# GpSimd makes two of the eight B products of a selective-scan layer, C is replicated ahead of a projection, and TensorE's filler products are set anew

## The chip, the cores and the metric

The kernel runs on one Trainium2 chip, as one program on 8 NeuronCores. Each core has five engines that work side by side, each through its own queue in program order: TensorE (PE, matrix products into PSUM), VectorE (DVE), ScalarE (ACT), GpSimd (POOL, which reads and writes SBUF only) and SyncE (SP, which issues DMAs). Engines wait for one another by semaphores. An instruction that waits holds up everything behind it on its engine. The metric is the device time of the slowest core in microseconds (us), the median of several runs.

## What is computed

The reference is two layers, each a Mamba-like selective scan (cross attention's place) and a mixture of experts, on x of shape (4, 256, 256). The part that the change touches is the scan of the first layer, for 256 channels, 16 states and 256 positions:

```python
u = silu(conv(in_proj(ctx)) + conv_b)
dt_lo, B, C = split(x_proj @ u)                 # 8, 16 and 16 rows
delta = softplus(dt_proj @ dt_lo + dt_b)
state_t = state_{t-1} * exp(delta_t * A) + (delta_t * u_t) * B_t
y_t = sum_n state_t[n] * C_t[n]
x = x + tanh(g) * (y + D * u) * silu(layernorm(x))
```

After it come a mixture of 14 experts (two chosen, all computed as dense products) with a shared expert, then the same pair of layers with other weights. The second layer's scan depends on the context alone, so its projections and its dt are computed early, among the first layer's scan units.

## The kernel before

Each pair of cores has one of four batches. A core computes the whole first layer (256 tokens) and its own 128 tokens of the second layer's experts.

**The scan in units.** Channels lie on the 128 partitions (two halves h), and the 16 states are worked in 8 units g = 0 to 7 of two states. One unit is a tile of 128 x 1024 numbers (2 halves, 2 states, 256 positions), in one of `STATES = 5` slots of the tile `state`. The steps of a unit are:

- `brep` g (TensorE, L958): replicates the two rows of B from `bstack` onto all partitions, into the PSUM bank `ps_b` (g even) or `ps_x` (g odd). It waits until the unit that used the bank before, g-2, has been multiplied (semaphore `dbu_done`).
- `crep` g (TensorE, L958): the same with C, always into bank `ps_out1`, after `ccopy` g-1.
- `ccopy` g (ScalarE, L724): copies it to `c_now`, which has two slots. It waits until GpSimd has finished `cmul` g-2.
- `decay` g (ScalarE, L825): four exponentials into `ps_decay`, two slots, after `scan` g-2.
- `bmul` g (VectorE, L1465): `state` = delta*u times B, reading B from PSUM. From g = 5 on it waits for `sum` g-5, whose slot it takes.
- `scan` g (VectorE, L1478; the last in two halves, L1473 and L1475): the recurrence.
- `cmul` g (GpSimd, L579): `state` times `c_now`.
- `sum` g (TensorE, L986, two fp32 products against the identity): adds the unit up in bank `ps_out0`. Ahead of `sum` 0 stands one such product for D*u (L969, `skip`). It waits for `dt_taken`, since `ps_out0` first holds two results for the second layer.

**The second layer's early steps.** `prep` is `proj(1)` on TensorE (L925, bank `ps_out0`) and then, on ScalarE, three copies out of it (`xdt`, `bstack`, `rest`). `dt` is `dt(1)` on TensorE (L935, also `ps_out0`) and on ScalarE an absolute value and a copy of it (L770, L724), after which `dt_taken` is given.

**The order** is one list that `order()` writes. Every engine walks it and issues its own kinds of step, so that a step's place in the list is its place in the queue of its engine. `keep_warm(bank, n)` issues n bf16 products of zeros (L942) whose result nobody uses: they occupy TensorE. There are three such groups before the scan: 6 ahead of `in_proj(0)` (L918), 6 ahead of `in_proj(1)`, 3 ahead of `proj(0)`.

## Time and profile before

| | us |
|---|---|
| device time, median of 3 runs | 157.47 (156.7 to 157.5) |
| the profiled execution, device time | 157.59 |
| its span on the slowest core, core 3 | 155.7 |
| spans of the 8 cores | 153.5 to 155.7 |
| busy: PE, DVE, ACT, POOL | 136.1, 126.0, 90.2, 81.3 |

The span runs from a core's first instruction to its last; 1.9 us of the device time lie around it. All rows below are of core 3, unless a group says otherwise. In a row of the timeline, the first number is the start in us from the span's start, the second the duration, and a bracket at the end is the idle time before it with what ended it. `ps_out` stands for both banks, `ps_out0` and `ps_out1`. PEld rows (weight loads, beside the products) are left aside. PEclk is TensorE's granted clock, 1.00 for 2.4 GHz and 0.50 for 1.2 GHz.

### The profile page before, as it was taken

How to read it: one execution, taken by the hardware profiler on the slowest of the kernel's cores; microseconds unless marked ns; L12 is line 12 of the kernel's file. 1: busy time of each engine (PE TensorE's matmuls, PEld its weight loads, DVE VectorE, ACT ScalarE, POOL GpSimd, SP SyncE). 2: the span in 40 equal slices, each digit the busy share in tenths (PEclk: the TensorE clock that was granted, in tenths of full speed). 3: DMA queues.
4: the chain of work that ended last, by engine and by line, in shares of the span. 5: the costliest groups of instructions: out<-in, count | busy, mean ns of one | idle time of the engine just before them, and what ended most of it. 6: DMA issues, size and time to landing. Idle time of an engine off the chain costs nothing.

```text
span 155.7 us, 2129 instructions; the slowest of 8 cores (153.5 to 155.7 us)
## 1 busy us (share of the span) xinstructions
PE 136.1 (87%) x545; PEld 80.9 (52%) x545; DVE 126.0 (81%) x301; ACT 90.2 (58%) x205; POOL 81.3 (52%) x67
## 2 busy tenths in 40 slices
PE   6894657996768589989999999999999998999993
PEld 1462433352324254545655656556556744888892
DVE  0289999989999879999989989998963883678562
ACT  3247999779873023657596596695844421264540
POOL 3002176757775460064698799979969111036420
PEclk9999655599999999999999999999999999999999
DMA  4799999999000006999402202111021000000000
GB/s 120 163 279 330 326 242 303 324 348 307 11 0 0 0 0 195 274 277 352 118 4 69 65 5 67 24 44 72 0 67 67 2 0 0 4 0 2 0 0 34
DMA packets 7355, 17.50 MB, mean 112 GB/s; under 512 B 1072, under 2 KB 1840, under 8 KB 7344
## 3 DMA queue, kind: packets, MB, share of 16 engines
q1 hardware_dynamic: 7200, 17.24, 36.5%
q10 hardware_dynamic: 144, 0.13, 0.3%
q8 instruction: 4, 0.07, 0.2%
q14 instruction: 7, 0.06, 0.1%
HBM read 17.24 MB, written 0.13 MB: 112 GB/s over the span
## 4 chain that ended last, share of the span: by engine, by line
PE 63%; DVE 16%; ACT 7%; issue 7%; DMA 2%; POOL 2%; DVEq 0%; POOLq 0%
PE ps_gu L1069 24%; PE ps_out L1101 15%; PE ps_out L986 4%; PE ps_t L1083 4%; DMA ctx_t<-ctx_in 2%; PE ps_out L942 2%; DVE state L1478 2%; PE ps_gu L918 2%; PE ps_b L942 2%; PE ps_b L1069 2%; ACT ps_decay L825 2%; POOL state L579 2%; DVE hid L1451 1%; PE ps_b L958 1%; PE ps_out L969 1%
## 5 line engine op out<-in xcount | busy, mean ns | idle before, releaser
L1069 PE MATMUL ps_gu<-wide_raw,xn_next 128*128 128x512 f32 x88 | 42.0, 599 | 0.5 <-ACT xn_next L724 0.5
L643 POOL TENSOR_TENSOR wide_hl<-wide_raw,wide_hl 128x1024 fp32r<-128x1024 f32 x9 | 21.3, 2363 | 9.9 <-ACT wide_hl L724 9.9
L903 ACT ACTIVATE th<-ps_gu 128x256 f32<-128x256 f32 x29 | 11.1, 384 | 23.8 <-PE ps_gu L1069 23.8
L579 POOL TENSOR_TENSOR state<-state,c_now 128x1024 f32<-128x1024 f32 (+1 forms) x9 | 17.9, 1994 | 8.5 <-DVE state L1478 8.5
L1101 PE MATMUL ps_out<-down_w,hid_t 128*128 128x256 f32 x88 | 22.3, 380 | 0.0
L1069 PEld LDWEIGHTS ps_gu<-wide_raw,xn_next 128*128 128x128 f32 x88 | 15.7, 190 | 11.7 <-issue 10.5
L1490 DVE TENSOR_TENSOR_SCAN state<-ps_x,state 128x512 f32<-128x512 f32 x16 | 19.6, 1224 | 0.6
L1451 DVE SCALAR_TENSOR_TENSOR hid<-ps_gu,cw,th 128x128 f32<-128x128 f32 (+11 forms) x63 | 18.3, 335 | 0.9
L650 POOL TENSOR_TENSOR down_lo<-down_w,down_hi 128x512 fp32r<-128x512 f32 x9 | 11.5, 1281 | 12.5 <-ACT down_hi L724 12.5
L1531 DVE SCALAR_TENSOR_TENSOR th<-th,ps_gu 128x256 f32<-128x256 f32 x29 | 12.0, 413 | 6.4 <-ACT th L903 5.9
L986 PE MATMUL ps_out<-state,const 128*128 128x512 f32 x24 | 12.9, 666 | 3.6 <-POOL state L579 3.6
L1478 DVE TENSOR_TENSOR_SCAN state<-ps_decay,state 128x1024 f32<-128x1024 f32 x7 | 16.0, 2283 | 0.0
L1101 PEld LDWEIGHTS ps_out<-down_w,hid_t 128*128 128x128 f32 x88 | 15.2, 190 | 1.2
L810 ACT ACTIVATE ps_x<-delta,a_neg 128x255 f32<-128x255 f32 x32 | 13.9, 471 | 1.2 <-DVE state L1490 1.2
L825 ACT ACTIVATE ps_decay<-delta,a_neg 128x255 f32<-128x255 f32 x32 | 13.3, 468 | 0.9 <-DVE state L1478 0.9
L685 POOL TENSOR_TENSOR state<-state,c_now 128x512 f32<-128x512 f32 x7 | 8.9, 1274 | 5.7 <-DVE state L1490 5.7
L1083 PEld LDWEIGHTS ps_t<-const,hid 128*128 128x128 f32 x54 | 6.7, 140 | 9.4 <-issue 8.0
L1083 PE MATMUL ps_t<-const,hid 128*128 128x128 f32 x54 | 10.4, 274 | 1.0 <-issue 0.9
L1485 DVE TENSOR_TENSOR state<-du,ps_b 128x512 f32<-128x512 f32 x16 | 10.8, 677 | 0.0
L724 ACT ACTIVATE hid_t<-ps_t 128x256 f32<-128x256 f32 x22 | 8.4, 382 | 4.2 <-PE ps_t L1083 2.9
L724 ACT ACTIVATE wide_hl<-wide_raw 128x1024 fp32r<-128x1024 f32 x9 | 9.4, 1046 | 0.0
L986 PEld LDWEIGHTS ps_out<-state,const 128*128 128x128 f32 x24 | 4.7, 213 | 8.9 <-issue 4.5
(194 smaller groups left out, 239.3 us busy)
## 6 DMA issues: line engine op xcount, KB each, us to landing
wide_raw<-wide_in SPq DMA_DIRECT2D x20, 512.0 KB, 11.3
down_w<-down_in SPq DMA_DIRECT2D x20, 256.0 KB, 13.0
pack<-pack_in SPq DMA_DIRECT2D x2, 273.0 KB, 6.4
conv_w<-conv_in SPq DMA_DIRECT2D x2, 133.0 KB, 4.1
x<-x_in SPq DMA_DIRECT2D x1, 256.0 KB, 3.5
ctx_t<-ctx_in ACTq DMA_DIRECT2D x1, 129.5 KB, 3.8
ctx_t<-ctx_in SPq DMA_DIRECT2D x1, 129.5 KB, 5.5
out<-x_own SPq DMA_DIRECT2D x1, 128.0 KB, 1.7
```

The source lines that it names most:

```text
L579: return ops.tensor_tensor(states, states, c.broadcast_to([P, halves.stop - halves.start, 2, L]), ALU.mult)
L643: nc.gpsimd.tensor_tensor(wide_hl[:, j, 0], wide_raw[:, j, 0], wide_hl[:, j, 1].bitcast(F32), ALU.subtract).then_inc(wide_lo_done, 1)
L724: return nc.scalar.activation(to, src, ACT.Identity)
L810: ins = nc.scalar.activation(ps_x[:, i * L + 1:(i + 1) * L], delta[:, 1, h, 1:L], ACT.Exp, scale=a_neg[:, 1, n:n + 1])
L825: ins = nc.scalar.activation(ps_decay[g % 2][:, o + 1:o + L], delta[:, 0, h, 1:L], ACT.Exp, scale=a_neg[:, 0, n:n + 1])
L986: mm = pe.matmul(ps_out[0][:], ident, unit(g)[:, :, i], start=False, stop=False)
L1069: mm = pe.matmul(gu_bank(arg)[:], xn, w, start=(i == 0), stop=(i == len(prods) - 1))
L1083: mm = pe.transpose(hid_bank(arg)[:, blk * P:(blk + 1) * P], hid[:, arg % HIDS, blk * P:(blk + 1) * P], ident)
L1101: mm = pe.matmul(ps_out[t][:, 0:D], left[:, arg % 2, blk], right[:, blk * D:(blk + 1) * D], start=(j == 0 and k == blk == 0), stop=(j == N ...
L1451: ins = nc.vector.scalar_tensor_tensor(out=hid[:, i % HIDS, f0:f1], in0=gu_bank(i)[:, PIECE + f0:PIECE + f1], scalar=cw[y][:, t, e:e + 1], ...
L1478: nc.vector.tensor_tensor_scan(s, a[:], s, 0.0, ALU.mult, ALU.add).then_inc(scan_done, 1)
L1490: nc.vector.tensor_tensor_scan(s, ps_x[:], s, 0.0, ALU.mult, ALU.add).then_inc(scan_done, 1)
```

## The change

1. `bmul` 2 and `bmul` 5 (`POOL_UNITS`) are issued by GpSimd instead of VectorE. GpSimd can't read PSUM, so ScalarE first copies the replicated B to SBUF (`b_copy`, tile `b_now`).
2. The order of the first units is rewritten: `brep` 2, its copy and `decay` 1 go ahead of `prep`. `crep` 2 and `brep` 5, with `ccopy` 2, `b_copy` 5 and `decay` 3, go ahead of `dt`.
3. The fillers: 8, 3 and 1 ahead of `in_proj(0)`, `in_proj(1)` and `proj(0)` instead of 6, 6 and 3, and two new groups, 10 behind `dt(0)` and 6 ahead of `proj(1)`.
4. GpSimd computes the two inverse standard deviations (L664) after `bmul` 2.

```diff
--- before.py
+++ after.py
@@ -80,6 +80,8 @@
 LAST_UNIT = NQ - 1
+POOL_UNITS = (2, 5)
+
 HIDDEN_LAG, TURN_LAG, DOWN_LAG = (0, 1), (2, 3), (3, 4)
 HIDDEN_AT = {0: (0,), 1: (), 2: (), 3: (1,), 4: (2,), 5: (3, 4)}
@@ -125,25 +127,32 @@
     o = []
-    o.extend([("brep", 0), ("brep", 1), ("crep", 0), ("decay", 0), ("prep", 1), ("bmul", 0)])
+    o.extend([("brep", 0), ("brep", 1), ("crep", 0), ("decay", 0), ("bmul", 0), ("brep", 2), ("b_copy", 2),
+              ("decay", 1), ("ccopy", 0), ("prep", 1), ("bmul", 1), ("brep", 3), ("brep", 4)])
     for g in range(NQ):
-        o.append(("ccopy", g))
-        if g + 1 < NQ:
-            o.extend([("decay", g + 1), ("bmul", g + 1)])
+        if 0 < g < NQ - 1 and g + 1 not in POOL_UNITS:
+            o.append(("bmul", g + 1))
         if g in LATE_AT and LATE_AT[g] != "dt":
             o.append((LATE_AT[g], 1))
         o.append(("scan", g))
         if g == GATE_UNIT:
             o.append(("factors", 0))
-        if g + 2 < NQ:
-            o.append(("brep", g + 2))
+        if g == 0:
+            o.append(("bmul", POOL_UNITS[0]))
+        o.append(("cmul", g))
+        if g == 2:
+            o.append(("bmul", POOL_UNITS[1]))
+        if g + 1 < NQ and g != 1:
+            o.extend([("crep", g + 1), ("ccopy", g + 1)])
+        if g + 2 < NQ and g != 1:
+            o.append(("decay", g + 2))
         if LATE_AT.get(g) == "dt":
-            o.append(("dt", 1))
-        o.append(("cmul", g))
-        if g + 1 < NQ:
-            o.append(("crep", g + 1))
+            o.extend([("crep", g + 2), ("ccopy", g + 2), ("brep", POOL_UNITS[1]), ("b_copy", POOL_UNITS[1]),
+                      ("decay", g + 3), ("dt", 1)])
         if g >= 1:
             o.append(("sum", g - 1))
+        if g in (3, 4):
+            o.append(("brep", g + 3))
     o.extend([("late", 0), ("sum", NQ - 1)])
     o.extend([("gate", 0), ("rest", 1), ("turn_y", 0), ("renorm", 0), ("turn_x", 0), ("x_parts", 0)])
     o.append(("skip", 1))
@@ -283,6 +292,7 @@
+        b_now = sb("b_now", [P, 2 * L])
@@ -398,6 +408,8 @@
+        b_copied = sem("b_copied")
+        dbu_by_pool = sem("dbu_by_pool")
@@ -508,6 +520,18 @@
             return NQ + NH * (g - NQ) + h
+        def pool_units(g):
+
+            return sum(1 for n in POOL_UNITS if n <= g)
+
+        def units_by_vector(g):
+
+            return g + 1 - pool_units(g)
+
+        def half_units_by_vector(g, h):
+
+            return halves_done(g, h) - len(POOL_UNITS)
+
         def turn_bank(t):
             return (ps_x, ps_t)[t]
@@ -672,8 +696,6 @@
             pool.wait_ge(du_ready, 1)
             pool.wait_ge(b_split, 1)
             weigh_u(0)
-            for t in range(NH):
-                inverse_std(Z_NORM[0] + t)
             def cmul_own(g):
@@ -692,8 +714,23 @@
                     pool.wait_ge(acc_done, g - NQ)
                     nc.gpsimd.tensor_tensor(acc[:], acc[:], own, ALU.add).then_inc(acc_done, 1)
+            def bmul(g):
+
+                b = b_now[:].rearrange("p (i l) -> p i l", i=2)
+                pool.wait_ge(du_ready, 1)
+                pool.wait_ge(b_copied, pool_units(g))
+                if g >= STATES:
+                    pool.wait_ge(*state_read(g - STATES))
+                nc.gpsimd.tensor_tensor(unit(g), du[:, 0].unsqueeze(2).broadcast_to([P, NH, 2, L]),
+                                        b.unsqueeze(1).broadcast_to([P, NH, 2, L]), ALU.mult).then_inc(dbu_by_pool, 1)
+
             for what, arg in steps:
-                if what == "cmul":
+                if what == "bmul" and arg in POOL_UNITS:
+                    bmul(arg)
+                    if arg == POOL_UNITS[0]:
+                        for t in range(NH):
+                            inverse_std(Z_NORM[0] + t)
+                elif what == "cmul":
                     if arg < NQ:
                         whole = slice(0, NH)
                         parts = {LAST_UNIT - 1: (slice(0, 1), slice(1, NH)), LAST_UNIT: (slice(0, 1),)}.get(arg, (whole,))
@@ -834,6 +871,11 @@
                     if arg >= 2:
                         wait_weighted(act, arg - 2)
                     copy(c_now[:, arg % 2, 0:cols], c_bank(arg)).then_inc(c_copied, 1)
+                elif what == "b_copy":
+                    act.wait_ge(brep_psum, arg + 1)
+                    if arg > POOL_UNITS[0]:
+                        act.wait_ge(dbu_by_pool, pool_units(arg) - 1)
+                    copy(b_now[:], b_bank(arg)[:]).then_inc(b_copied, 1)
                 elif what == "decay":
                     decays(arg)
                 elif what == "half_decay":
@@ -942,13 +984,14 @@
                     pe.matmul(bank[:], idle[:, 0:P], idle[:], start=True, stop=True)
             pe.wait_ge(idle_set, 1)
-            keep_warm(ps_out[1], 6)
+            keep_warm(ps_out[1], 8)
             in_proj(0)
-            keep_warm(ps_out[1], 6)
+            keep_warm(ps_out[1], 3)
             in_proj(1)
-            keep_warm(ps_out[1], 3)
+            keep_warm(ps_out[1], 1)
             proj(0)
             dt(0)
+            keep_warm(ps_out[1], 10)
             def rep(bank, g, first, part, done):
@@ -1005,7 +1048,12 @@
                     if arg == 0:
                         pe.wait_ge(sel_s, 16)
-                    wait(pe, dbu_done, arg - 1 if arg < NQ else halves_done(arg, 0))
+                    if arg >= NQ:
+                        pe.wait_ge(dbu_done, half_units_by_vector(arg, 0))
+                    elif arg - 2 in POOL_UNITS:
+                        pe.wait_ge(b_copied, pool_units(arg - 2))
+                    elif arg >= 2:
+                        pe.wait_ge(dbu_done, units_by_vector(arg - 2))
                     rep(b_bank(arg), arg, 0, slice(0, L), brep_psum)
                 elif what == "crep":
@@ -1021,6 +1069,7 @@
                 elif what == "sum":
                     add_up(arg)
                 elif what == "prep":
+                    keep_warm(ps_out[0], 6)
                     proj(1)
                 elif what == "dt":
                     dt(1)
@@ -1455,7 +1504,7 @@
                 ins.then_inc(hid_done, 1)
             for what, arg in steps:
-                if what == "bmul":
+                if what == "bmul" and arg not in POOL_UNITS:
                     dve.wait_ge(du_ready, 1)
                     dve.wait_ge(brep_psum, arg + 1)
@@ -1465,7 +1514,10 @@
                     nc.vector.tensor_tensor(unit(arg), du[:, 0].unsqueeze(2).broadcast_to([P, NH, 2, L]),
                                             b.unsqueeze(1).broadcast_to([P, NH, 2, L]), ALU.mult).then_inc(dbu_done, 1)
                 elif what == "scan":
-                    dve.wait_ge(dbu_done, arg + 1)
+                    if arg in POOL_UNITS:
+                        dve.wait_ge(dbu_by_pool, pool_units(arg))
+                    else:
+                        dve.wait_ge(dbu_done, units_by_vector(arg))
                     dve.wait_ge(decay_ready, arg + 1)
                     s, a = state[:, arg % STATES], ps_decay[arg % 2]
                     if arg == LAST_UNIT:
@@ -1484,7 +1536,7 @@
                     b = b_bank(g)[:].rearrange("p (i l) -> p i l", i=2)
                     nc.vector.tensor_tensor(unit(g)[:, h], du[:, 1, h].unsqueeze(1).broadcast_to([P, 2, L]), b,
                                             ALU.mult).then_inc(dbu_done, 1)
-                    dve.wait_ge(dbu_done, halves_done(g, h) + 1)
+                    dve.wait_ge(dbu_done, half_units_by_vector(g, h) + 1)
                     dve.wait_ge(decay_ready, halves_done(g, h) + 1)
                     s = state[:, g % STATES, h * 2 * L:(h + 1) * 2 * L]
                     nc.vector.tensor_tensor_scan(s, ps_x[:], s, 0.0, ALU.mult, ALU.add).then_inc(scan_done, 1)
```

How it stands on the engines. First TensorE's queue from `proj(1)` (`ps_out0<-u`) or the group ahead of it to the first sum: `ps_b` and `ps_x` from `bstack` are `brep`, `ps_out1` from `bstack` is `crep`, `ps_out0<-xdt` is `dt(1)`, the rows with `skip` and `state` are D*u and `sum` 0. Before:

```order
L925 MATMUL ps_out0<-u,pack1 128x256 x2
L958 MATMUL ps_b<-bstack,sel 128x256 x2
L935 MATMUL ps_out0<-xdt,pack1 128x256 x2
L958 MATMUL ps_out1<-bstack,sel 128x256 x2
L958 MATMUL ps_x<-bstack,sel 128x256 x2
L958 MATMUL ps_out1<-bstack,sel 128x256 x2
L969 MATMUL ps_out0<-skip,const 128x512
L986 MATMUL ps_out0<-state,const 128x512 x2
L958 MATMUL ps_b<-bstack,sel 128x256 x2
L958 MATMUL ps_out1<-bstack,sel 128x256 x2
```

Now:

```order
L1001 MATMUL ps_b<-bstack,sel 128x256 x2
L984 MATMUL ps_out0<-idle 128x512 x6
L967 MATMUL ps_out0<-u,pack1 128x256 x2
L1001 MATMUL ps_x<-bstack,sel 128x256 x2
L1001 MATMUL ps_b<-bstack,sel 128x256 x2
L1001 MATMUL ps_out1<-bstack,sel 128x256 x4
L1001 MATMUL ps_x<-bstack,sel 128x256 x2
L977 MATMUL ps_out0<-xdt,pack1 128x256 x2
L1012 MATMUL ps_out0<-skip,const 128x512
L1029 MATMUL ps_out0<-state,const 128x512 x2
L1001 MATMUL ps_out1<-bstack,sel 128x256 x2
```

`dt(1)` stood behind `brep` 2. Now it stands behind `brep` 2 (first row), six fillers, `proj(1)`, `brep` 3 and 4, `crep` 1 and 2 (the row of four) and `brep` 5, and `brep` 5 waits for VectorE's `bmul` 3, which reads the same bank. D*u and `sum` 0 follow `dt(1)` at once, and `crep` 3 follows `sum` 0, as it did.

Next ScalarE's queue from the last step of `prep` (`gate_f`) on: `c_now` rows are `ccopy`, `ps_decay` rows decays, and the two `sp_w<-ps_out0` rows give `dt_taken`. Before:

```order
L849 ACTIVATE gate_f<-row 128x4
L724 ACTIVATE c_now<-ps_out1 128x512
L825 ACTIVATE ps_decay1<-delta,a_neg 128x255 x4
L770 ACTIVATE sp_w<-ps_out0 128x512
L724 ACTIVATE sp_w<-ps_out0 128x512
L724 ACTIVATE c_now<-ps_out1 128x512
L825 ACTIVATE ps_decay0<-delta,a_neg 128x255 x4
L724 ACTIVATE c_now<-ps_out1 128x512
```

Now:

```order
L891 ACTIVATE gate_f<-row 128x4
L761 ACTIVATE c_now<-ps_out1 128x512
L862 ACTIVATE ps_decay0<-delta,a_neg 128x255 x4
L761 ACTIVATE c_now<-ps_out1 128x512
L761 ACTIVATE b_now<-ps_x 128x512
L862 ACTIVATE ps_decay1<-delta,a_neg 128x255 x4
L807 ACTIVATE sp_w<-ps_out0 128x512
L761 ACTIVATE sp_w<-ps_out0 128x512
L811 ACTIVATE sp_w<-sp_w 128x512
L761 ACTIVATE c_now<-ps_out1 128x512
```

The two dt steps stood behind `ccopy` 0 and `decay` 1; now they stand behind `ccopy` 1, `decay` 2, `ccopy` 2 (which waits for GpSimd's `cmul` 0), the new copy of B for unit 5 and `decay` 3. `ccopy` 3 and `decay` 4 follow them, behind the exponential of dt.

On GpSimd `bmul` 2 stands between the products with D (`skip`) and the two inverse deviations, ahead of `cmul` 0, and `bmul` 5 behind `cmul` 2, with a wait for the first sum.

## Rows read from the trace of the kernel before

**Rows 1.** busy time by stretch, behind the scan; PEclk is the granted clock

```profile
core 3: us, PE busy (x) PEld busy (x) DVE busy (x) ACT busy (x) POOL busy (x), PEclk, DMA share, GB/s
...
54.00:98.00 44.00, 42.07 (x163) 24.02 (x164) 40.55 (x106) 27.30 (x65) 27.55 (x19) 1.00 0.42 126
```

**Rows 2.** the same columns, before and in the scan

```profile
13.65:17.07 3.42, 0.96 (x7) 0.51 (x6) 3.20 (x14) 3.18 (x6) 1.37 (x2) 1.00 1.02 331
...
27.30:30.70 3.40, 3.40 (x6) 1.31 (x5) 3.40 (x6) 2.74 (x7) 2.36 (x1) 0.50 1.02 323
30.70:51.00 20.30, 15.54 (x52) 7.05 (x50) 19.10 (x18) 14.26 (x27) 13.15 (x7) 1.00 0.40 135
```

**Rows 3.** the same columns on core 4, one stretch

```profile
18.07:21.48 3.41, 1.52 (x7) 0.79 (x6) 3.41 (x3) 3.34 (x11) 2.85 (x4) 1.00 0.99 307
```

**Rows 4.** VectorE's groups, 19 to 50 us: busy us, mean ns | idle before

```profile
L1478 DVE TENSOR_TENSOR_SCAN state<-ps_decay,state 128x1024 f32<-128x1024 f32 x7 | 16.0, 2283 | 0.0
L1465 DVE TENSOR_TENSOR state<-du,ps_b 128x1024 f32<-128x1024 f32 x4 | 4.8, 1208 | 0.8 <-PE ps_b L958 0.8
```

**Rows 5.** timeline, VectorE: bmul 0, scans 0 and 1, bmul 4, scan 4

```profile
19.45 1.22 DVE L1465 TENSOR_TENSOR state<-du,ps_b 128x1024 f32<-128x1024 f32 x1
...
21.72 2.28 DVE L1478 TENSOR_TENSOR_SCAN state<-ps_decay,state 128x1024 f32<-128x1024 f32 x1
...
25.03 2.28 DVE L1478 TENSOR_TENSOR_SCAN state<-ps_decay,state 128x1024 f32<-128x1024 f32 x1
...
31.58 1.22 DVE L1465 TENSOR_TENSOR state<-du,ps_b 128x1024 f32<-128x1024 f32 x1 [0.77 <-PE ps_b L958]
...
36.03 2.28 DVE L1478 TENSOR_TENSOR_SCAN state<-ps_decay,state 128x1024 f32<-128x1024 f32 x1
```

**Rows 6.** timeline, ScalarE: tap, xdt, ccopy 0, dt copy, decay 3, ccopy 3

```profile
10.23 0.56 ACT L750 ACTIVATE xc<-ps_gu,conv_half 128x256 f32<-128x256 f32 x1 [0.38 <-PE ps_gu L918]
...
20.95 0.36 ACT L724 ACTIVATE xdt<-ps_out 8x256 f32<-8x256 f32 x1
...
22.23 0.60 ACT L724 ACTIVATE c_now<-ps_out 128x512 f32<-128x512 f32 x1
...
24.80 0.59 ACT L724 ACTIVATE sp_w<-ps_out 128x512 f32<-128x512 f32 x1
...
27.82 1.67 ACT L825 ACTIVATE ps_decay<-delta,a_neg 128x255 f32<-128x255 f32 x4
...
31.73 0.60 ACT L724 ACTIVATE c_now<-ps_out 128x512 f32<-128x512 f32 x1 [1.68 <-PE ps_out L958]
```

**Rows 7.** timeline, GpSimd: D*u, inverse deviations, cmul 0

```profile
19.52 1.82 POOL L658 TENSOR_SCALAR skip<-u,pack 128x256 f32<-128x256 f32 x2 [3.45 <-DVE du L1168]
...
21.30 1.09 POOL L664 TENSOR_TENSOR rstd<-rstd,minus_half 128x1 f32<-128x1 f32 x2
...
24.15 2.35 POOL L579 TENSOR_TENSOR state<-state,c_now 128x1024 f32<-128x1024 f32 x1 [1.76 <-DVE state L1478]
```

**Rows 8.** timeline, TensorE: brep 2, skip product, sum 1

```profile
20.82 0.58 PE L958 MATMUL ps_b<-bstack,sel 128*128 128x256 bf16 x2 [0.95 <-DVE state L1465]
...
26.33 1.91 PE L969 MATMUL ps_out<-skip,const 128*128 128x512 f32 x2
...
31.52 1.88 PE L986 MATMUL ps_out<-state,const 128*128 128x512 f32 x4
```

**Rows 9.** timeline, TensorE: 6 fillers, in_proj(0), 6 fillers, proj(1)

```profile
1.30 2.74 PE L942 MATMUL ps_out<-idle 128*128 128x512 bf16 x6 [1.30 <-POOL idle L632]
...
4.65 2.06 PE L918 MATMUL ps_gu<-ctx_t,conv_w 128*128 128x259 f32 x4 [0.60 <-DMA ctx_t<-ctx_in]
...
6.51 2.76 PE L942 MATMUL ps_out<-idle 128*128 128x512 bf16 x6
...
17.82 2.04 PE L925 MATMUL ps_out<-u,pack 128*128 128x256 f32 x4 [0.87 <-DVE u L1124]
```

**Rows 10.** timeline, TensorE of core 6: its in_proj(0)

```profile
3.93 2.07 PE L918 MATMUL ps_gu<-ctx_t,conv_w 128*128 128x259 f32 x4
```

## The prediction

> **What bounds the kernel now.** I read the spans of the cores first, then busy time by stretch, then VectorE's groups and the timeline of the scan, engine by engine. The reader should see three things.
>
> First, behind the scan TensorE does 42.07 us of work in 44 [rows 1]. The change touches nothing there, and all of it starts from what the scan gives, so a scan that ends a microsecond later or earlier moves the end by as much.
>
> Second, in the scan VectorE is the bound. A unit costs a product (1208 ns) and a scan (2283 ns), and these groups wait only once, 0.8 us [rows 4]. They overlap a little: scan 1 starts 3.31 us behind scan 0 (25.03 - 21.72). From the start of `bmul` 0 (19.45) bmul 0 to 1 and to scan 0 take 2.27 us, so a product is worth 1.13 and a scan 2.20 of the queue's time [rows 5]. The one wait, 0.77 us ahead of `bmul` 4, is for `brep` 4 [rows 5].
>
> Third, why TensorE was late there: its clock was 0.50 until 30.7 [rows 2]. In 13.65 to 17.07 it worked 0.96 us of 3.42 at 1.00, and behind that the clock was down; it came back only after a stretch in which TensorE worked 3.40 of 3.40 us [rows 2]. On core 4 it fell after 1.52 of 3.41 [rows 3]. Prices at either clock: an fp32 product of 512 columns is 1.88/2 = 0.94 at 1.00 (I use 0.86 back to back, as the sum of four rows, two products, ends 1.72 later plus a tail of some 0.16), and 1.91 at 0.50 (1.71 plus the tail) [rows 8]. A filler is 2.74 us for six, 0.427 each, at 0.50, and half that at 1.00 [rows 9].
>
> **The change, part by part.** Times are in the frame of core 3 before; `bmul` 4 and everything else of that trace keep their places there.
>
> *What VectorE saves.* Two products at 1.13: 2.26 us, both ahead of scan 4. If the 0.77 went too, scan 4 would start at 36.03 - 2.26 - 0.77 = 33.0 instead of 36.03. From scan 4 on VectorE does the same in both kernels (products 6 and 7, scans 4 to 7), so the start of scan 4 carries the whole difference.
>
> *GpSimd.* D*u ends at 21.3. `bmul` 2 needs `brep` 2 (20.82, 0.58 long) and ScalarE's copy (0.6), so it starts near 22.0. Its price isn't in the trace: I bound it by `cmul`, 2.35 for the same 128 x 1024 and two SBUF inputs [rows 7], from above, and by VectorE's 1.2 [rows 4] from below; it is the same engine and shape as `cmul`, so 2.35. Then the deviations, 1.09: `cmul` 0 runs 25.4 to 27.8 instead of 24.15 to 26.5 [rows 7]. Were the product at the lower bound, `cmul` 0 would end 1.1 earlier.
>
> *ScalarE.* `ccopy` 2 waits for `cmul` 0, so it starts at 27.85. Behind it stand `b_copy` 5 and `decay` 3. Their lengths are 0.59 and 1.67 [rows 6]; with an overlap of 0.1 between neighbours, near VectorE's 0.08 (1.22 - 1.14), I take 0.48 and 1.60 of the queue. The dt copies start at 27.85 + 0.48 + 0.48 + 1.60 = 30.4 and end at 31.5. Before, the second ended at 24.80 + 0.59 = 25.4 [rows 6]. So `dt_taken` comes 6.1 us later. This is what the move of `dt` costs, and its queue neighbours decide it: `dt(1)` itself runs near 27.6, behind `brep` 5, which waits for `bmul` 3 (26.1 + 1.2 = 27.3).
>
> *TensorE behind it.* D*u, `sum` 0 and then `crep` 3 stand behind `dt_taken`. GpSimd's `bmul` 5 waits for `sum` 0 as well, but `crep` 3 is what ends last: `ccopy` 3, `decay` 4, scan 4. At 1.00: 31.55 + 0.86 + 1.72 + 0.22 (`crep`) = 34.35, + 0.1 + 0.5 + 1.67 = 36.65, so scan 4 at 36.7, 0.7 later than 36.03. At 0.50: 31.55 + 1.71 + 3.42 + 0.43 = 37.1, + 0.1 + 0.5 + 1.67 = 39.4, 3.4 later. VectorE would stand idle from 33.2 on.
>
> *Which clock.* Between the end of `crep` 1 near 24.5 and `dt_taken` at 31.5 TensorE has two replications and `dt(1)`, about 1.5 us of work in 7. That is less than what it had ahead of either fall, 0.96 of 3.42 and 1.52 of 3.41 [rows 2, 3], once a whole such stretch lies in it. So I take 0.50. It comes back only when `sum` 0 and its neighbours have kept TensorE busy.
>
> *The fillers.* The new 6 ahead of `proj(1)` stand behind `brep` 2, which waits for `bmul` 0. Ahead of them TensorE has only three replications and then nothing until 20.8, so on some cores the clock is down for them. `proj(1)` then ends at 21.4 + 2.56 + 2.04 [rows 9] = 26.0; at 1.00 at 21.2 + 1.28 + 1.02 = 23.5, when ScalarE is still busy until 24.1 (copy of B from 21.4, `decay` 1, `ccopy` 0). Behind it come three copies and `gate_f` (22.23 - 20.95 = 1.28 [rows 6]). Early: 25.4, and `decay` 2 is done at 27.5, in time for scan 2. Late: `ccopy` 1 at 27.4, `decay` 2 done at 29.6, scan 2 2.2 late, and `ccopy` 2 at 29.5 instead of 27.85, which moves the whole chain above by 1.6. The eight cores differ in when the clock falls, and the slowest counts, so I add 0.5 of the 1.6. The 10 fillers behind `dt(0)` cost nothing: 2.1 to 4.3 us, done before `bmul` 0 needs the two B banks.
>
> *The start.* Eight fillers at 0.50 end at 1.30 + 8 x 0.427 = 4.72, so `in_proj(0)` starts there: +0.07 on core 3 (4.65), +0.8 on core 6 (3.93) [rows 9, 10]. With 3 fillers instead of the 6 that ran 6.51 to 9.27, `in_proj(1)` can start 1.28 earlier, more than the 0.38 that ScalarE waited for it ahead of the first tap (the first step of the second layer's convolution) [rows 6]. With the overlap of 0.1 core 3 gains 0.48, less the 0.07: 0.4. The other cores had no such wait and lose up to 0.8, but they were 0.9 us or more ahead. So -0.4 on the slowest.
>
> **Sum:** +3.4 + 0.5 - 0.4 = +3.5. The profiled execution took 157.59, 0.12 over the median of 157.47: 161.1 against the profile, 161.0 against the median.
>
> **Rivals.**
> - *The clock stays up through the second sum.* Sum: +0.7 - 0.4 = +0.3, 157.8, no change. For it: the 16 new fillers are between the places where the clock fell. The page "TensorE: Matmul & The Clock Gate" of the Trainium skill, section "Why this matters for your kernels", says that throughput drops are avoided by leaving no long idle gaps between bursts of products; by it such fillers would hold the clock, if they stood in the gaps, and the trace agrees that it falls behind little work (0.96 of 3.42). Against it: none stands between 24.5 and 31.5. Chance 0.10.
> - *Faster: the dt steps don't hold the sums.* If `dt_taken` came by 28 (GpSimd's product and ScalarE's queue both much shorter than the rows say), `sum` 0 would be done by about 31 and scan 4 could start at 33.0 to 35: -1.4 to -3.4 with the start, about 155.2. It decides once `dt_taken` is below about 30 at clock 1.00. For it: VectorE is the bound and does 2.26 us less. Against: the row order on ScalarE gives 31.5 with no free term but `bmul` 2. Chance 0.06.
> - *Slower still: both low.* `proj(1)` late by the clock and the sums at 0.50: scan 4 at 41.0, +5.0 - 0.4 = +4.6, 162.1. It ends beyond that only if the clock is down behind `sum` 0 as well. Chance 0.14, with a tail to 163.
>
> **Numbers.** My forecast (scan 4 2.5 to 4.3 late, 159.6 to 161.8) has 0.70. The range 158.6 to 162.6 takes in the rival with both low and the lower part of the price of GpSimd's product (1.1 less: 159.9). Left out are the warm rival and the faster one. A change of 0.5% (0.8 us) is about what a measurement of this kernel can tell from none: faster 0.06, same 0.09, slower 0.85.
>
> **What would show it.** Right: VectorE idle 3 us or more just ahead of scan 4, released by a decay; ScalarE idle ahead of `ccopy` 3, waiting for `crep` 3; the dt copies 5 to 7 us later than before; PEclk near 0.50 while D*u and `sum` 0 run; GpSimd idle ahead of `bmul` 5; two `state<-du,b_now` of about 2.35 us. Wrong: no idle time ahead of scan 4, or the clock up there. I would be wrong most cheaply if GpSimd's product with two broadcast inputs isn't `cmul`'s 2.35, or if TensorE's work between 24.5 and 31.5 is enough to keep its clock.

## The result and the profile after

The changed kernel takes 162.26 us, median of 4 runs (160.82 to 162.58), against 157.49 (156.70 to 157.99) of before on the same chip: ratio 1.0296, 95% interval 1.0259 to 1.0332. It is slower by 4.8 us. I had forecast 161.0 in a range of 158.6 to 162.6, and 159.6 to 161.8 with a chance of 0.70; the result is above the second and inside the first. Some executions of either kernel fall into a slower state (one die at a lower granted clock, up to 10% longer); medians and ratios in this document are of the others. The profiled execution took 162.58; its slowest core is core 5, with a span of 160.8 (the others 157.9 to 159.7). All rows of after are of core 5.

VectorE first, the rows that answer to [rows 5]: `bmul` 0, scans 2 and 3, scan 4.

```profile
18.75 1.22 DVE L1514 TENSOR_TENSOR state<-du,ps_b 128x1024 f32<-128x1024 f32 x1
...
27.85 2.29 DVE L1530 TENSOR_TENSOR_SCAN state<-ps_decay,state 128x1024 f32<-128x1024 f32 x1 [1.25 <-ACT ps_decay L862]
...
31.37 2.28 DVE L1530 TENSOR_TENSOR_SCAN state<-ps_decay,state 128x1024 f32<-128x1024 f32 x1
39.53 2.29 DVE L1530 TENSOR_TENSOR_SCAN state<-ps_decay,state 128x1024 f32<-128x1024 f32 x1 [5.88 <-ACT ps_decay L862]
```

VectorE now stands idle for 5.88 us ahead of scan 4 where before it waited 0.77 us for `brep` 4. Scan 4 starts 20.78 us behind `bmul` 0; before it was 16.58 [rows 5]. The bracket names ScalarE's decay, so ScalarE is next, against [rows 6]: `ccopy` 2, the two dt steps, `ccopy` 3, `decay` 4.

```profile
27.69 0.58 ACT L761 ACTIVATE c_now<-ps_out 128x512 f32<-128x512 f32 x1
...
30.23 0.59 ACT L807 ACTIVATE sp_w<-ps_out 128x512 f32<-128x512 f32 x1
30.71 0.59 ACT L761 ACTIVATE sp_w<-ps_out 128x512 f32<-128x512 f32 x1
...
37.28 0.60 ACT L761 ACTIVATE c_now<-ps_out 128x512 f32<-128x512 f32 x1 [5.46 <-PE ps_out L1001]
37.78 1.66 ACT L862 ACTIVATE ps_decay<-delta,a_neg 128x255 f32<-128x255 f32 x4
```

`decay` 4 is late because it stands behind `ccopy` 3, and that waited 5.46 us for `crep` 3. TensorE, against [rows 8]: `brep` 2, the six fillers, `proj(1)`; then D*u, `sum` 0, `crep` 3, `sum` 1.

```profile
20.12 0.58 PE L1001 MATMUL ps_b<-bstack,sel 128*128 128x256 bf16 x2 [3.86 <-DVE state L1514]
20.50 2.76 PE L984 MATMUL ps_out<-idle 128*128 128x512 bf16 x6
23.06 1.21 PE L967 MATMUL ps_out<-u,pack 128*128 128x256 f32 x4
...
31.40 2.04 PE L1012 MATMUL ps_out<-skip,const 128*128 128x512 f32 x2 [3.22 <-issue]
33.24 3.62 PE L1029 MATMUL ps_out<-state,const 128*128 128x512 f32 x4
36.65 0.60 PE L1001 MATMUL ps_out<-bstack,sel 128*128 128x256 bf16 x2
37.08 1.89 PE L1029 MATMUL ps_out<-state,const 128*128 128x512 f32 x4
```

TensorE had been idle 3.22 us when the second dt step ended at 31.30 and released D*u, and then D*u and `sum` 0 ran at half speed: `sum` 0 took 3.62 us and `sum` 1, the same work, 1.89. The stretches say it too, against [rows 1, 2]:

```profile
27.30:30.70 3.40, 0.88 (x4) 0.41 (x3) 2.85 (x5) 3.40 (x9) 2.63 (x2) 0.93 0.97 289
30.70:37.00 6.30, 5.60 (x8) 2.28 (x9) 2.95 (x2) 1.12 (x3) 1.94 (x1) 0.50 1.01 355
37.00:51.00 14.00, 12.04 (x38) 5.19 (x36) 11.36 (x8) 13.20 (x27) 11.79 (x6) 1.00 0.07 26
58.00:98.00 40.00, 38.25 (x149) 21.71 (x148) 36.98 (x95) 24.88 (x60) 24.11 (x16) 1.00 0.42 132
```

TensorE worked 0.88 us of 3.40, its granted clock fell within that stretch (mean 0.93), stayed at 0.50 (1.2 GHz) while the sums ran, and was back behind them. Behind the scan TensorE is 96% busy as before (38.25 of 40; before 42.07 of 44). GpSimd, against [rows 7]: `bmul` 2, the deviations, `cmul` 0 and 1, then `bmul` 5.

```profile
21.48 2.35 POOL L724 TENSOR_TENSOR state<-du,b_now 128x1024 f32<-128x1024 f32 x1 [0.85 <-ACT b_now L761]
23.80 1.09 POOL L688 TENSOR_TENSOR rstd<-rstd,minus_half 128x1 f32<-128x1 f32 x2
24.85 4.66 POOL L603 TENSOR_TENSOR state<-state,c_now 128x1024 f32<-128x1024 f32 x2
...
37.03 2.35 POOL L724 TENSOR_TENSOR state<-du,b_now 128x1024 f32<-128x1024 f32 x1 [4.39 <-PE ps_out L1029]
```

The product with B costs GpSimd 2.35 us, twice VectorE's 1.2 [rows 4]. The start, against [rows 9]:

```profile
1.30 3.59 PE L984 MATMUL ps_out<-idle 128*128 128x512 bf16 x8 [1.30 <-POOL idle L656]
4.69 1.87 PE L960 MATMUL ps_gu<-ctx_t,conv_w 128*128 128x259 f32 x4
6.39 0.81 PE L984 MATMUL ps_out<-idle 128*128 128x512 bf16 x3
```

And the end, the store of the result: its issue and its landing on core 5. Before, core 3 issued it at 153.56 and it landed 1.7 us later.

```profile
157.32 0.35 SPq L650 DMA_DIRECT2D out<-x_own  x1
```

```profile
out<-x_own SPq DMA_DIRECT2D x1, 128.0 KB, 3.1
```

**All eight cores.** One core can mislead, so here are the start of `bmul` 0 and three distances, read in the timelines of every core of a kernel's profiled execution, each as the median core (scan 4 also as lowest and highest). "dt" is the end of the second dt step. The device time is the median of each kernel's runs; before had 157.2 to 157.6 in every comparison. A difference between two rows of it is clear only where their ratios to before are, since the kernels ran at different times and not all on one chip.

| kernel | `bmul` 0 starts | dt behind it | scan 4 behind it | store's issue behind scan 4 | device time |
|---|---|---|---|---|---|
| before | 17.98 | 5.9 | 16.37 (15.7 to 16.7) | 117.6 | 157.5 |
| after | 18.55 | 12.4 | 20.54 (19.5 to 20.9) | 117.8 | 162.26 |
| e1 dt early | 18.33 | 10.0 | 16.12 (15.1 to 17.8) | 118.0 | 158.73 |
| e2 sum 0 late | 18.42 | 12.3 | 15.15 (14.9 to 16.2) | 122.5 | 160.85 |
| e3 no six fillers | 18.24 | 12.1 | 20.01 (19.1 to 20.5) | 117.8 | 161.18 |
| e4 VectorE's products | 18.29 | 12.8 | 20.33 (19.0 to 21.1) | 117.6 | 161.26 |
| e5 before, new start | 18.59 | 5.6 | 16.28 (15.7 to 16.8) | 117.6 | 158.00 |
| e6 fillers in the pause | 18.08 | 13.3 | 18.90 (17.9 to 19.5) | 118.0 | 160.20 |
| e7 = e1 + e3 | 18.33 | 9.1 | 16.77 (16.2 to 17.3) | 117.8 | 158.23 |
| b1 reordered | 18.05 | 6.1 | 14.62 (14.6 to 15.3) | 118.0 | 156.36 |
| b3 factors late | 18.56 | 6.2 | 13.31 (13.3 to 13.4) | 118.1 | 155.15 |
| b4 b3 + old start | 18.09 | 6.2 | 13.36 (13.4 to 13.5) | 118.1 | 154.90 |
| b2 b3 + VectorE's products | 18.41 | 5.6 | 15.52 (15.5) | 117.9 | 156.95 |

From before to after the median core loses 4.17 us between `bmul` 0 and scan 4, 0.57 ahead of `bmul` 0, and 0.19 behind scan 4: 4.93, beside the 4.8 of the device time.

### The profile page after: what moved, and what is told of

It reads as the page before. It is cut to its first block, busy times and chain, and to the rows that moved or that the text cites. A ratio compares the mean times of both kernels' runs of the same rounds, so it can differ in the third digit from the quotient of the medians.

```text
span 160.8 us, 2158 instructions; the slowest of 8 cores (157.9 to 160.8 us)
## 1 busy us (share of the span) xinstructions
PE 137.3 (85%) x558; PEld 81.1 (50%) x558; DVE 123.9 (77%) x299; ACT 90.8 (56%) x207; POOL 85.9 (53%) x69
## 4 chain that ended last, share of the span: by engine, by line
PE 61%; DVE 21%; issue 9%; POOL 4%; ACT 2%; DVEq 0%; POOLq 0%; ACTq 0%
PE ps_gu L1118 24%; PE ps_out L1150 15%; PE ps_out L984 4%; PE ps_t L1132 4%; PE ps_out L1029 3%; DVE xc L1166 3%; DVE state L1530 2%; PE ps_b L984 2%; PE ps_b L1118 2%; POOL state L724 1%; POOL state L603 1%; PE ps_b L1001 1%; PE ps_out L1012 1%; DVE hid L1500 1%; PE ps_gu L960 1%
## 5 line engine op out<-in xcount | busy, mean ns | idle before, releaser
L1118 PEld LDWEIGHTS ps_gu<-wide_raw,xn_next 128*128 128x128 f32 x88 | 15.7, 190 | 11.7 <-issue 10.5
L603 POOL TENSOR_TENSOR state<-state,c_now 128x1024 f32<-128x1024 f32 (+1 forms) x9 | 17.8, 1994 | 3.0 <-DVE state L1530 3.0
L1029 PE MATMUL ps_out<-state,const 128*128 128x512 f32 x24 | 13.3, 684 | 1.7 <-POOL state L603 1.7
L862 ACT ACTIVATE ps_decay<-delta,a_neg 128x255 f32<-128x255 f32 x32 | 13.3, 466 | 0.2 <-DVE ps_decay L1272 0.2
L984 PE MATMUL ps_out<-idle 128*128 128x512 bf16 x28 | 9.9, 505 | 1.3 <-POOL idle L656 1.3
```

What stands on the lines that cost most here:

```text
L603: return ops.tensor_tensor(states, states, c.broadcast_to([P, halves.stop - halves.start, 2, L]), ALU.mult)
L984: pe.matmul(bank[:], idle[:, 0:P], idle[:], start=True, stop=True)
L1029: mm = pe.matmul(ps_out[0][:], ident, unit(g)[:, :, i], start=False, stop=False)
L1118: mm = pe.matmul(gu_bank(arg)[:], xn, w, start=(i == 0), stop=(i == len(prods) - 1))
```

## The experiments

**e1_dt_early.** Theory: the dt product stands too late, and everything behind it waits. Rival: GpSimd's product or the clock is the cause, wherever dt stands.

```diff
-            o.extend([("crep", g + 2), ("ccopy", g + 2), ("brep", POOL_UNITS[1]), ("b_copy", POOL_UNITS[1]),
-                      ("decay", g + 3), ("dt", 1)])
+            o.extend([("dt", 1), ("crep", g + 2), ("ccopy", g + 2), ("brep", POOL_UNITS[1]), ("b_copy", POOL_UNITS[1]),
+                      ("decay", g + 3)])
```

> The changed kernel with one step moved: dt (the product on TensorE, its two copies on ScalarE) ahead of crep 2, ccopy 2, brep 5, b_copy 5 and decay 3 instead of behind them. Queue theory (the late dt copies hold the first sum, and behind it crep 3, decay 4 and scan 4): ScalarE reaches dt right behind decay 2, 2.7 us earlier, so scan 4 starts 17.6 to 18.9 us behind bmul 0 instead of 20.8, and the time is 159.2 to 160.4. GpSimd theory (the slower engine's product delays cmul 0 and all behind it): cmul 0 is where it was, 162. Filler theory (the new fillers cost the time): 162.

Measured 158.73 us (157.81 to 159.58), ratio to before 1.009 (1.0054 to 1.0127): 0.5 us below the queue theory's range. One swap of steps gives back 3.5 of the 4.8 us. Core 5, its scan 4, and its D*u and `sum` 0:

```profile
34.16 2.29 DVE L1530 TENSOR_TENSOR_SCAN state<-ps_decay,state 128x1024 f32<-128x1024 f32 x1 [0.50 <-ACT ps_decay L862]
```

```profile
28.84 1.10 PE L1012 MATMUL ps_out<-skip,const 128*128 128x512 f32 x2 [1.72 <-issue]
29.77 1.88 PE L1029 MATMUL ps_out<-state,const 128*128 128x512 f32 x4
```

With dt 2.4 us earlier the pause is 1.72 us instead of 3.22, the clock stays at 1.00 on this core, `sum` 0 takes 1.88, and scan 4 waits 0.5 us. That holds on four of the eight cores (1, 4, 5 and 6). On the other four the clock was low over D*u with dt early too (D*u 2.04 or 2.05, `sum` 0 2.4 to 3.4 us), so the late dt brings the low clock with it on some cores and not on all.

The swap undoes less than half of the delay of dt: it comes 10.0 us behind `bmul` 0, in after 12.4, before 5.9. The other 4.2 us stay: `prep` still stands behind `brep` 2, its copy, `decay` 1 and `ccopy` 0, and its product behind the six fillers.

**e2_sum0_late.** The same question from the other side: `crep` 3 no longer behind `sum` 0.

```diff
-        if g >= 1:
-            o.append(("sum", g - 1))
+        if g >= 2:
+            o.extend([("sum", 0), ("sum", 1)] if g == 2 else [("sum", g - 1)])
```

> The changed kernel with sum 0 (and D*u ahead of it) moved on TensorE behind crep 3, next to sum 1. Queue theory: scan 4 no longer waits for the first sum and starts 15 to 16 us behind bmul 0 (before 16.6, changed kernel 20.8), but GpSimd's bmul 5 still needs sum 0, so the wait goes to scan 5 and only 0.5 to 1.0 us come back: 161.0 to 161.9. GpSimd theory: the waits ahead of scan 4 stay, 162.

Measured 160.85 (160.61 to 161.08), ratio 1.0202 (1.0163 to 1.0241), just under the range. Scan 4 comes 5.4 us earlier than in after (15.15 behind `bmul` 0), and only 1.4 us of it reach the end. The wait has moved to VectorE's next step, here on core 5:

```profile
33.71 2.29 DVE L1530 TENSOR_TENSOR_SCAN state<-ps_decay,state 128x1024 f32<-128x1024 f32 x1 [0.32 <-ACT ps_decay L862]
40.64 1.22 DVE L1514 TENSOR_TENSOR state<-du,ps_b 128x1024 f32<-128x1024 f32 x1 [4.64 <-PE ps_b L1001]
```

`bmul` 6, ahead of scan 5, now waits 4.64 us for `brep` 6, which stands in TensorE's queue behind D*u and the first three sums; I had expected the wait at scan 5, for GpSimd's `bmul` 5. What must be right is the time at which the sums run, not what stands behind them.

**e3_no_six_fillers.** After, without `keep_warm(ps_out[0], 6)` ahead of `proj(1)`.

> The kernel after without its six filler matmuls ahead of the second projection of the second layer (in_proj of dt, B, C). Queue theory (the wait of scan 4 is the D*u product and sum 0 at half clock behind the dt product that VectorE, ScalarE and GpSimd reach late): the projection and dt come about 1 us earlier on the cores whose clock is low there, decay 2 is less late (scan 2 waits under 0.5 us where it waited 1.25), scan 4 starts 18.9 to 20.3 us behind bmul 0 instead of 20.8; 161.3 to 161.8 us. Rival (the fillers keep TensorE warm, so without them the sums of the first units run colder still): scan 4 over 21 us behind bmul 0 and 162.5 us or more.

Measured 161.18 (161.12 to 161.59), ratio 1.026 (1.0221 to 1.0299), just under the range. Scan 2 waits at most 0.36 us on any core (1.25 on core 5 of after), and scan 4 comes 0.5 us earlier on the median core. In device time it is 1.1 us by the medians and 0.6 by the ratios, whose intervals overlap: that the six fillers cost 0.5 us ahead of scan 4 in after is shown, that they cost more in all is not.

Without them `ccopy` 2 waits for GpSimd's `cmul` 0, 0.43 to 0.46 us on all eight cores (this is core 2). In after only core 3 has that wait; on the other seven ScalarE comes to `ccopy` 2 later than `cmul` 0 ends.

```profile
27.32 0.60 ACT L761 ACTIVATE c_now<-ps_out 128x512 f32<-128x512 f32 x1 [0.46 <-POOL state L603]
```

**e4_vector_products.** After with both products back on VectorE, no copies of B; order and fillers untouched. The line that decides; what only follows from it is left out here (the copies and `bmul` 5's place on GpSimd go, `bmul` 5 stands ahead of scan 4 on VectorE, and the semaphore counts change):

```diff
-                if what == "bmul" and arg not in POOL_UNITS:
+                if what == "bmul":
```

> The changed kernel, its order and its fillers, with both products back on VectorE and no copies of B (bmul 5 just ahead of scan 4). Queue theory: nothing is won, since dt stands where it stood: scan 4 19.5 to 20.8 us behind bmul 0, 161.5 to 162.3. GpSimd theory: the delay is gone, 157.5 to 158.5. Filler theory: 162.

Measured 161.26 (160.55 to 161.88), ratio 1.0225 (1.0172 to 1.0277), a little below the range. The 2.26 us that the change takes off VectorE are worth nothing in this order: scan 4 starts 20.33 us behind `bmul` 0 with both products on VectorE and 20.54 with both on GpSimd, and the device time is 1.0 us lower with them on VectorE (the intervals of the ratios overlap a little). It also clears GpSimd's product: `cmul` 0 starts 4.7 us behind `bmul` 0 instead of 6.1, and dt comes as late as in after (12.8, there 12.4), with ScalarE waiting for `proj(1)` instead (2.29 us on core 2, and 0.60 for the dt product). Core 2, where VectorE does the product of unit 5 in the middle of the same wait:

```profile
31.59 2.28 DVE L1528 TENSOR_TENSOR_SCAN state<-ps_decay,state 128x1024 f32<-128x1024 f32 x1
37.42 1.22 DVE L1512 TENSOR_TENSOR state<-du,ps_x 128x1024 f32<-128x1024 f32 x1 [3.55 <-PE ps_out L1027]
40.00 2.29 DVE L1528 TENSOR_TENSOR_SCAN state<-ps_decay,state 128x1024 f32<-128x1024 f32 x1 [1.36 <-ACT ps_decay L860]
```

**e5_start_fillers.** Before, with the fillers of the start alone: 8, 3 and 1, and 10 behind `dt(0)`.

> The kernel before with only the fillers of the start changed: 8, 3 and 1 instead of 6, 6 and 3, and 10 behind dt(0). Queue theory: bmul 0 starts 0.4 to 0.7 us earlier on the slowest core and 0.3 to 0.9 later on the others, the time 156.9 to 157.9. Filler theory: a good part of the 4.8 us shows here, 159 or more.

Measured 158.00 (157.60 to 158.28), ratio 1.0024 (1.0003 to 1.0045). That isn't the gain of 0.4 that my sum had, but a loss of about 0.4. `bmul` 0 starts at 17.91 to 18.83 on the eight cores, before at 17.55 to 19.45. In these two executions the late core is gone, and six of the other seven are 0.3 to 1.3 us later (core 6 is 0.4 earlier).

**e6_fillers_in_gap.** Seven fillers where TensorE pauses ahead of D*u.

```diff
+                    pe.wait_ge(c_copied, 3)
+                    keep_warm(ps_out[1], 7)
                     pe.wait_ge(dt_taken, 1)
```

> The kernel after with seven more filler matmuls put into TensorE's pause of 3.2 us ahead of the D*u product, behind the C product they may not overtake. Clock theory (the pause lets the clock fall, and D*u and sum 0 then take 2.04 and 3.62 us instead of 1.10 and 1.88): where the clock stays at 1.00, D*u and sum 0 end up to 2.6 us earlier, and scan 4 starts up to 2.6 us earlier; on cores where it falls nonetheless nothing changes; 160.5 us if the slowest core is among the first, 162.3 us if not. Rival (the clock has no part, the queue order alone): scan 4 starts at 20.8 us behind bmul 0 on every core and sum 0 takes 1.88 us with no gain in time.

Measured 160.20 (159.34 to 160.34), ratio 1.0175 (1.0124 to 1.0225): 2.1 us less than after with nothing but idle work added, and below the range. Core 2, TensorE and its stretches:

```profile
28.07 3.15 PE L984 MATMUL ps_out<-idle 128*128 128x512 bf16 x7 [0.49 <-ACT c_now L761]
31.02 1.25 PE L1014 MATMUL ps_out<-skip,const 128*128 128x512 f32 x2
32.11 1.88 PE L1031 MATMUL ps_out<-state,const 128*128 128x512 f32 x4
```

```profile
27.50:31.00 3.50, 3.01 (x8) 0.87 (x7) 3.48 (x5) 3.50 (x9) 2.03 (x2) 0.56 1.00 310
31.00:34.40 3.40, 3.40 (x10) 1.68 (x10) 2.32 (x2) 0.65 (x2) 1.55 (x2) 0.95 1.00 358
```

`sum` 0 takes 1.88 us on seven of the eight cores, as the clock theory wanted, but on only one of them, core 7, because the clock stayed at 1.00. On core 2 it was 0.50 from the first filler (28.07) to 31.3 and 1.00 from 31.6 on: it came back while D*u ran, whose 1.25 us lie between the 1.10 of the one level and the 2.04 of the other. In after, on core 5, it came back only behind `sum` 0. So even core 0, whose D*u ran at 0.50 throughout (1.91), has scan 4 19.45 behind `bmul` 0, 1.1 less than in after, which I had said couldn't be. From the end of dt to scan 4 the median core takes 5.7 us, in after 8.2. The rule that I quoted from the Trainium skill, page "TensorE: Matmul & The Clock Gate", section "Why this matters for your kernels", asks for no long idle gap between bursts. With this gap filled the clock stayed up on core 7 and fell near the first filler on the others, so the trace agrees with the rule on one core of eight.

**e7_dt_early_no_six.** The edits of e1 and e3 together.

> The first experiment's order (the second layer's dt product ahead of the replication of C for unit 2 and of unit 5's B) with the six fillers ahead of the projection taken out as well. Queue theory: both delays go; scan 2 waits under 0.5 us, scan 4 starts 15.8 to 17.3 us behind bmul 0 (before: 16.6); 157.5 to 158.5 us, that is 0.3 to 1.2 us below the first experiment's 158.7. Rival (the fillers only fill, the dt product's place is the whole of it): 158.7 us, no change against the first experiment.

Measured 158.23 (157.73 to 158.78), ratio 1.0049 (1.0021 to 1.0076). The time and scan 4 are inside what the queue theory gave, but against e1 the gain is 0.5 us by the medians and the intervals of the ratios overlap, and scan 4 isn't earlier: 16.77 behind `bmul` 0, in e1 16.12. The cores differ less: in e1 they lie between 15.1 and 17.8, here between 16.2 and 17.3. D*u takes 2.04 or 2.05 us on all eight cores here, in e1 1.10 on four. So in these two executions the six fillers delay the projection (dt comes 10.0 us behind `bmul` 0 with them and 9.1 without) and go with a clock that is up over the sums on half of the cores. Which of the two counts for more in the device time is not shown.

One more thing differs. The two z_shift on VectorE took 2.7 us on all eight cores of e7, in e1 0.20 on seven. They meet three `cmul` in a row on GpSimd; on core 0, shown here, both end at 31.6. b1 and b3 take this up.

```profile
28.91 2.68 DVE L1278 SCALAR_TENSOR_TENSOR z_shift<-mv,rstd 128x1 f32<-128x1 f32 x2
```

```profile
24.60 6.98 POOL L603 TENSOR_TENSOR state<-state,c_now 128x1024 f32<-128x1024 f32 x3
```

On seven cores VectorE then still waits for a decay ahead of scan 4 (0.3 to 0.9 us), so this held nothing up there.

**b1_reordered.** After with products of units 2 and 4 on GpSimd; `prep` again right behind `crep` 0; `dt` behind `brep` 3 and ahead of `crep` 1; the deviations as a step of their own (`inv`); the list of first steps written out; no six fillers.

```diff
+FIRST_STEPS = [
+    ('bmul', 0), ('bmul', 1), ('decay', 0), ('scan', 0), ('brep', 0), ('brep', 1),
+    ('crep', 0), ('prep', 1), ('b_copy', 2), ('decay', 1), ('brep', 2), ('ccopy', 0),
+    ('factors', 0), ('inv', 0), ('bmul', 2), ('brep', 3), ('cmul', 0), ('dt', 1),
+    ('bmul', 3), ('scan', 1), ('decay', 2), ('brep', 4), ('ccopy', 1), ('crep', 1),
+    ('decay', 3), ('b_copy', 4), ('scan', 2), ('scan', 3), ('sum', 0), ('decay', 4),
...
```

> The change with its idea kept (two B products on GpSimd, now of units 2 and 4) and its cost taken out: the dt product of the second layer ahead of all that only later units need, sum 0 behind the decays of units 2 and 3, no six fillers, and the same other fillers at the start. If the wait of scan 4 was the queue's order, and VectorE is what bounds the stretch once it is gone, VectorE saves the two products of 1.2 us and the waits of 0.8 us: scan 4 about 13.6 us behind bmul 0 (16.6 before), the end 2.9 to 3.5 us earlier than before: 154 to 155 us. Rival (GpSimd at 2.35 us a product cannot feed VectorE in time, or the clock is low through the sums in any order): scan 4 16 us or more behind bmul 0 and 157.5 us or more.

Measured 156.36 (155.42 to 156.72), ratio 0.9937 (0.991 to 0.9963): faster than before, but by 1 us of 3, and above the range. Core 3, VectorE, and GpSimd's `bmul` 2 and `cmul` 0:

```profile
20.79 2.28 DVE L1517 TENSOR_TENSOR_SCAN state<-ps_decay,state 128x1024 f32<-128x1024 f32 x1
22.98 1.15 DVE L1266 SCALAR_TENSOR_TENSOR z_shift<-mv,rstd 128x1 f32<-128x1 f32 x2
24.05 0.14 DVE L1274 TENSOR_SCALAR gate_f<-gate_f 128x1 f32<-128x1 f32 x1
24.12 1.21 DVE L1501 TENSOR_TENSOR state<-du,ps_x 128x1024 f32<-128x1024 f32 x1
25.24 6.86 DVE L1517 TENSOR_TENSOR_SCAN state<-ps_decay,state 128x1024 f32<-128x1024 f32 x3
```

```profile
21.70 2.34 POOL L712 TENSOR_TENSOR state<-du,b_now 128x1024 f32<-128x1024 f32 x1 [0.24 <-ACT b_now L749]
24.01 2.34 POOL L591 TENSOR_TENSOR state<-state,c_now 128x1024 f32<-128x1024 f32 x1
```

VectorE has no wait left, yet two operations on 128 numbers take 1.15 us where they took 0.20 before. They end with GpSimd's product. The next run tests that.

**b3_factors_late.** `('factors', 0)` moved to just ahead of `('bmul', 6)`, nothing else.

> The reordered kernel with one step moved on VectorE: the gate's three small operations (two z_shift of 128x1 and one on gate_f) go from behind scan 0, where the two z_shift took 1.15 us together and ended with GpSimd's product of unit 2, to just ahead of the B product of unit 6. Theory (VectorE's small operation was held while GpSimd ran its product): they take 0.2 us there if GpSimd is idle, everything behind scan 0 is 0.9 us earlier, 155.4 to 155.9 us. Rival (the 1.15 us was time that the stretch would lose anyway to the chain of decays on ScalarE): a wait for ps_decay takes its place and the time stays at 156.5 us.

Measured 155.15 (154.89 to 155.33), ratio 0.9847 (0.9802 to 0.9893). Scan 4 is 1.3 us nearer to `bmul` 0, more than the 0.9 of the theory (the three operations leave that place with their own length, 22.98 to 24.12 on core 3 of b1), and the time is a little below its range. Core 1, VectorE, and the place on GpSimd:

```profile
36.58 0.20 DVE L1266 SCALAR_TENSOR_TENSOR z_shift<-mv,rstd 128x1 f32<-128x1 f32 x2
36.70 0.15 DVE L1274 TENSOR_SCALAR gate_f<-gate_f 128x1 f32<-128x1 f32 x1
```

```profile
31.81 4.66 POOL L591 TENSOR_TENSOR state<-state,c_now 128x1024 f32<-128x1024 f32 x2
36.87 5.91 POOL L591 TENSOR_TENSOR state<-state,c_now 128x1024 f32<-128x1024 f32 x3 [0.40 <-ACT c_now L749]
```

GpSimd is idle from 36.47 to 36.87, and there the same two operations take 0.20 us.

**b4_factors_late_old_start.** b3 with the start fillers of before.

> The kernel b3 with the start fillers of before (6, 6 and 3 filler matmuls around the input projections, none behind the first dt product) in place of 8, 3, 1 and 10. If the new start fillers cost what the experiment on them alone showed (158.06 against 157.55 us), this is 0 to 0.5 us faster than b3: 155.0 to 155.8 us. Rival (the ten fillers behind the first dt product keep the clock up for the sums, which decide the later units): slower than b3 by 0.5 us or more.

Measured 154.90 (154.16 to 155.76), ratio 0.9843 (0.979 to 0.9896). `bmul` 0 starts 0.5 us earlier on the median core, but the difference to b3 (0.25 us) is within both intervals. Inconclusive, apart from this: the ten fillers behind `dt(0)` aren't needed.

**b2_reordered_vector.** b3 with both products on VectorE: what are they worth once nothing else is late?

> The kernel b3 with both B products back on VectorE, in the same order of steps and with the same fillers. If VectorE bounds the stretch and GpSimd has the room, each product adds its 1.13 us on VectorE: 2.2 us later, 157.6 to 158.2 us, about the time of before, and the whole gain of the reordered kernel is the two products. Rival (GpSimd's two products of 2.35 us delay the C products and sums as much as VectorE saves, the gain being the order): 155.5 to 156.5 us.

Measured 156.95 (156.49 to 157.54), ratio 0.9973 (0.9947 to 0.9999): between the two ranges and a little nearer to the rival's. Scan 4 is 2.2 us later than in b3, on every core, near the 2.26 of two products; the device time is 1.8 us longer. So GpSimd's products give 1.8 us in this order, and gave nothing in the order of the change (e4). The order alone is worth 0.4 us against before, which my expectation (about the time of before) had at none.

## Why the prediction was right, and where its terms were off

The change is slower for the reason given, the late dt steps and the sums at half clock behind them, but not every term came out. The 162.26 is close to the 162.1 of my rival with both low; that is luck, as that rival had scan 4 5.0 us late and a gain of 0.4 at the start, and the runs have 4.2 and a loss. Term by term:

- *The dt steps late.* Forecast `dt_taken` at 31.5, 12.05 us behind `bmul` 0; measured 31.30, 12.55 behind it. GpSimd's product took `cmul`'s 2.35, and `cmul` 0 started 6.10 behind `bmul` 0 (forecast 5.95). The missing 0.5 us are the next term. The size is right, but what I had `ccopy` 2 wait for is not what released it: on seven of the eight cores it followed `decay` 2 without a wait, so ScalarE's own queue behind the late projection set the time, and `cmul` 0 had ended some 0.4 us earlier. With GpSimd's product gone (e4) dt is as late. The two paths lie so close together that the sum did not show it.
- *`proj(1)` late by the clock, +0.5.* `ccopy` 2 started 8.94 us behind `bmul` 0 on core 5, where I had 8.40 without the delay: +0.54. Against the 8.55 of the cores of e3 with the same `cmul` 0 it is 0.4. e3, without the six fillers, has scan 4 0.5 earlier. Right in size, and near the same on most cores: on six of the eight scan 2 waited 1.0 us or more.
- *The sums at half clock, +3.4.* From the end of the second dt step to scan 4: forecast 7.9, measured 8.23. With the term above that makes 4.20 us (20.78 - 16.58) where I had 3.9. On the median core it is 4.17. e1 takes the wait away, e6 shows the clock's share. A low clock over these products is not new: before, D*u took 1.91 or 1.92 us on all eight cores, but started 6.9 us behind `bmul` 0 on core 3 instead of 12.65, where it cost VectorE no more than the 0.77 ahead of `bmul` 4.
- *The start, -0.4.* **This step failed.** Core 5 starts `bmul` 0 0.70 us before the core 3 of before, so on the slowest cores it looks better than forecast. But I had worked it out from one late core of one execution. The median core starts 0.57 us later, and the fillers alone cost about 0.4 us of device time (e5: 0.05 to 0.7 by the interval of the ratio), with the other sign. I had written that the other cores lose up to 0.8, and then let them have slack that they do not always have: in the runs of before, the slowest span is sometimes 154.6 and sometimes 156.9. From -0.4 to +0.4 is 0.8 us, and with the 0.3 of the term above that is 1.1 of the 1.3 us by which the median is over my forecast.
- *The store, not in the sum.* On core 5 3.5 us lie between the store's issue and the end of the span, on core 3 of before 2.1. In three of the four runs of after, one core ends at 160.3 to 160.8 and the others by 159.7; in the fourth all end by 159.0, and that run took 160.82, close to my 161.0. The same late landing is seen on cores 0, 3 and 4 of b1, where b3's eight cores have none. No run here tells why.
- *What I named as signs.* All are there: the idle time ahead of scan 4, ScalarE's 5.46 ahead of `ccopy` 3, dt 5.9 us later (31.30 against 25.39), 0.50 over the sums, GpSimd's 4.39 ahead of `bmul` 5.

Of the rivals, the warm clock needed work for TensorE in the pause, and e6 shows what that is worth (2.1 us of 4.8). The faster one needed dt in time, and b1 and b3 show that it is real: once dt comes 6.1 us behind `bmul` 0 (before 5.9), the two products count.

## What to carry to other kernels

A step's place in a shared order is its place in every engine's queue. Before moving a step past others, list what those others wait for; here dt went behind a later projection and more copies and decays on ScalarE, and with it the first sums, 6 us late. When two paths to a step lie within half a microsecond, as GpSimd's product and ScalarE's own queue did here, taking one away brings no more than that. Taking work off the bounding engine pays only if nothing else is late there: the same two products gave nothing in one order and 1.8 us in the other. Work out a start on all cores, not on the latest of one execution.

## What the runs showed of the hardware

- **VectorE held by GpSimd.** On all eight cores of b1 the two z_shift (128x1, both inputs in SBUF) took 1.1 to 1.8 us and ended with GpSimd's product. In e7 they took 2.7 us on all eight cores and ended with the third `cmul` on core 0. VectorE's scans and B products, with one input in PSUM, keep 2.28 and 1.2 us beside a busy GpSimd, and GpSimd keeps 2.35. The page "SBUF — State Buffer" of the Trainium skill, section "SBUF: two separate sides", says that a VectorE operation with two SBUF inputs and a GpSimd operation that reads SBUF take a shared pair of ports exclusively, for the whole instruction, whoever is first. The trace agrees, for GpSimd being first: the 1.15 us of b1 end with its product. Two tiny operations in the wrong place cost about 1.3 us of device time (b1 against b3, 1.2 by the medians and 1.4 by the ratios).
- **Fillers don't have to hold the clock to pay.** In e6 it was 0.50 over the fillers on seven cores and 1.00 for `sum` 0 on six of these; what counted was that the fillers, and not the sums, ran at 0.50.
- **A low clock costs only where someone waits.** In b3 D*u still took 2.05 us and `sum` 0 up to 3.5, and VectorE had no wait, since they ran 6 us earlier.
